# A depthwise convolution on TensorE: both channels of a pair in all 128 partitions, the halo as a second set of rows

**Trace summary.** How to read it: one execution, slowest core, us unless ns; L and a number is a source line. 1 busy time by engine, 2 the same in 40 slices (tenths; PEclk the granted TensorE clock), 3 DMA queues, 4 the chain that set the end, 5 groups by cost and what they waited for, 6 DMA issues and landing times.

```text
span 1280.1 us, 18192 instructions; the slowest of 8 cores (1256.1 to 1280.1 us)
## 1 busy us (share of the span) xinstructions
PE 1012.6 (79%) x6364; PEld 741.1 (58%) x6364; DVE 997.8 (78%) x2055; ACT 721.4 (56%) x756; POOL 560.7 (44%) x534
## 2 busy tenths in 40 slices
PE   3766666666666667667667999999999999999867
PEld 1322232232332223223327998999999999999834
DVE  6876877677777777777785777778888889989896
ACT  3555655555555555565555555556666666666535
POOL 6777877777878778787860000000000000000065
PEclk9888998888899888997998999999999999999989
DMA  6999999999999999999978798886666666667367
GB/s 177 324 309 318 321 317 302 308 298 311 311 307 308 299 309 314 311 317 303 330 275 241 234 265 248 258 271 220 223 223 224 224 223 224 225 222 242 117 232 307
DMA packets 110505, 345.44 MB, mean 270 GB/s; under 512 B 35728, under 2 KB 55376, under 8 KB 102224
## 3 DMA queue, kind: packets, MB, share of 16 engines
q1 hardware_dynamic: 97760, 338.66, 81.0%
q0 software_dynamic: 8192, 4.81, 1.8%
q10 hardware_dynamic: 4464, 0.83, 0.3%
HBM read 228.56 MB, written 115.61 MB: 269 GB/s over the span
## 4 chain that ended last, share of the span: by engine, by line
PE 45%; DMA 39%; DVE 5%; POOL 5%; ACT 3%; issue 3%; SPq 1%; ACTq 0%; POOLq 0%; DVEq 0%
PE psum L490 32%; DMA taps_x_kept_then_mixture<-in_x 31%; PE psum L458 11%; DMA n_conv_then_y_then_x_own<-conv_scratch 6%; POOL taps_x_kept_then_mixture L547 5%; ACT n_conv_then_y_then_x_own L610 1%; DMA taps_x_kept_then_mixture<-in_x_last_col 1%; ACT n_conv_then_y_then_x_own L629 1%; DVE taps_x_kept_then_mixture L866 1%; DVE psum L864 1%; DVE taps_x_kept_then_mixture L826 1%; PE psum L510 0%; PE psum L522 0%; DVE stats L800 0%; ACT taps_x_kept_then_mixture L590 0%
## 5 line engine op out<-in xcount | busy, mean ns | idle before, releaser
L458 PE MATMUL psum<-taps_x_kept_then_mixture 128*64 128x392 f32 x2048 | 427.2, 566 | 215.5 <-POOL taps_x_kept_then_mixture L547 122.5
L490 PE MATMUL psum<-xperts_projection_linear,n_conv_then_y_then_x_own 128*128 128x196 f32 x3136 | 525.7, 330 | 13.0 <-ACT n_conv_then_y_then_x_own L629 12.8
L490 PEld LDWEIGHTS psum<-xperts_projection_linear,n_conv_then_y_then_x_own 128*128 128x128 f32 x3136 | 520.8, 190 | 17.7 <-ACT n_conv_then_y_then_x_own L629 12.4
L458 PEld LDWEIGHTS psum<-taps_x_kept_then_mixture 128*64 128x64 f32 x2048 | 183.1, 155 | 422.0 <-issue 335.1
L547 POOL COPY taps_x_kept_then_mixture<-taps_x_kept_then_mixture 16x1344 f32<-16x1344 f32 x128 | 320.0, 2500 | 122.7 <-DMA taps_x_kept_then_mixture<-in_x 121.5
L714 DVE COPY taps_x_kept_then_mixture<-taps_x_kept_then_mixture 32x2688 f32<-32x2688 f32 x128 | 203.7, 1592 | 149.7 <-DMA taps_x_kept_then_mixture<-in_x 149.5
L590 ACT ACTIVATE taps_x_kept_then_mixture<-taps_x_kept_then_mixture 16x1344 f32<-16x1344 f32 x128 | 169.2, 1322 | 208.9 <-DMA taps_x_kept_then_mixture<-in_x 208.7
L752 DVE BATCH_NORM_STATS2 ept_and_stats_then_x_own<-n_conv_then_y_then_x_own 128x6 f32<-128x392 f32 x512 | 252.3, 555 | 11.5 <-ACT n_conv_then_y_then_x_own L610 7.6
L573 POOL TENSOR_TENSOR ept_and_stats_then_x_own<-ept_and_stats_then_x_own,affine 128x1568 f32<-128x1568 f32 (+2 forms) x5 | 14.2, 2862 | 559.6 <-DVE shift_rest L853 559.6
L629 ACT ACTIVATE n_conv_then_y_then_x_own<-n_conv_then_y_then_x_own,affine 128x1024 f32<-128x1024 f32 (+1 forms) x198 | 232.2, 1220 | 20.6 <-DMA n_conv_then_y_then_x_own<-conv_scratch 20.4
L610 ACT ACTIVATE n_conv_then_y_then_x_own<-psum 128x1568 f32<-128x1568 f32 x128 | 188.7, 1475 | 44.1 <-PE psum L458 37.5
(11 more groups left out here) (112 smaller groups left out, 426.2 us busy)
## 6 DMA issues: line engine op xcount, KB each, us to landing
taps_x_kept_then_mixture<-in_x SPq DMA_DIRECT2D x128, 784.0 KB, 13.8
conv_scratch<-n_conv_then_y_then_x_own SPq DMA_DIRECT2D x128, 688.0 KB, 13.7
n_conv_then_y_then_x_own<-conv_scratch SPq DMA_DIRECT2D x85, 1024.0 KB, 6.6
n_conv_then_y_then_x_own<-conv_of_last_columns SPq DMA_DIRECT2D x12, 1024.0 KB, 5.7
out<-taps_x_kept_then_mixture SPq DMA_DIRECT2D x15, 784.0 KB, 3.8
conv_of_last_columns<-taps_x_kept_then_mixture SPq DMA_DIRECT2D x11, 768.0 KB, 10.6
ept_and_stats_then_x_own<-in_x_own SPq DMA_DIRECT2D x7, 784.0 KB, 6.6
taps_x_kept_then_mixture<-in_x POOLq DMA_DIRECT2D x256, 18.0 KB, 6.5
```

The costliest lines, as they stand in the source:

```text
L458: done = nc.tensor.matmul(psum[p % 2][h * POS:(h + 1) * POS, j * BANK:j * BANK + SUB], taps_at[:, block % 2, 2 * (p % BLOCK_PAIRS) + h, :] ...
L490: done = nc.tensor.matmul(unit_psum(u)[:, t, 0:COLUMNS], y[:, u % CV_SLOTS, g, t * P:(t + 1) * P], weights[:, g, :], start=g == 0, stop=g ...
```

**Timings so far.**

- time, median of 3 (range): 1269.75 us (1267.3 to 1270.65)
- the profiled execution: its time, its span: 1281.88 us, 1280.1 us
- TensorE busy, share of the span: 1012.6 us, 79%
- VectorE, ScalarE, GpSimd busy: 997.8, 721.4, 560.7 us
- device memory read, written: 228.56 MB, 115.61 MB
- chain that ended last, by engine: TensorE 45%, DMA 39%, VectorE 5%, GpSimd 5%
- chain, largest lines: L490 32%, loads of the patches 31%, L458 11%
- spans of the cores: 1256.1 to 1280.1 us

**Task.**

```python
def _batchnorm(x, scale, bias):
    m = jnp.mean(x, axis=(0, 2, 3), keepdims=True)
    v = jnp.var(x, axis=(0, 2, 3), keepdims=True)
    xn = (x - m) * jax.lax.rsqrt(v + EPS)
    return xn * scale[None, :, None, None] + bias[None, :, None, None]
...
# x (32, 256, 56, 56), dw_w (256, 1, 3, 3), 4 experts, 64 gate features, all float32
residual = x
y = jax.lax.conv_general_dilated(x, dw_w, window_strides=(1, 1), padding=((1, 1), (1, 1)), feature_group_count=C, dimension_numbers=('NCHW', 'OIHW', 'NCHW'))
y = jax.nn.relu(_batchnorm(y, bn1_scale, bn1_bias))
q = jnp.einsum('nchw,dc->ndhw', y, proj_w) + proj_b[None, :, None, None]
q_norm2 = jnp.sum(q * q, axis=1)
p_norm2 = jnp.sum(prototypes * prototypes, axis=1)
qp = jnp.einsum('ndhw,ed->nehw', q, prototypes)
dist2 = q_norm2[:, None] + p_norm2[None, :, None, None] - 2.0 * qp
weights = jax.nn.softmax(-jnp.abs(gamma) * dist2, axis=1)
expert_out = jnp.einsum('nchw,eoc->neohw', y, expert_w)
mixed = jnp.einsum('neohw,nehw->nohw', expert_out, weights)
out = jax.nn.relu(_batchnorm(mixed, bn2_scale, bn2_bias) + residual)
```

**Patch.** A patch now lands in all 128 partitions, position by channel, in one set of 1568 columns; its halo stands beside it as a second set of 1568 columns in the same partitions. A convolution of a pair is two matmuls for each column group, both 128 rows by 128 outputs, accumulated in PSUM: first the patch, then the halo. The matrix of taps is therefore 128 x 128 for each of the two sets, with the two channels interleaved, and each block of four pairs (instead of eight) is prepared by two parts of 92 small matmuls (instead of four parts of 16), each read out by three copies (instead of one). ScalarE copies the rows below for both channels in one instruction, VectorE those beside and the last column, which comes in through a small tile, and GpSimd copies the corner from the rows beside, where before it was loaded twice from device memory. The loads of the last row and column are issued behind the store of the pair.

```diff
-TOP = [(r, c) for c in reversed(range(SIDE)) for r in range(HALO)]
+CORNER = [(1, 1), (0, 1), (0, 0), (1, 0)]
 LEFT = [(r, c) for c in range(HALO) for r in range(HALO, SIDE)]
+TOP = [(r, c) for r in range(HALO) for c in reversed(range(HALO, SIDE))]
 INNER = [(r, c) for r in range(HALO, SIDE) for c in range(HALO, SIDE)]
 QUAD = P // 4
-BASE = TOP + LEFT + INNER
-SOURCE = BASE[:QUAD]
-BELOW_AT, BASE_AT, BESIDE_AT = 0, QUAD, 3 * QUAD
-CORNER_FROM, CORNER_AT, CORNER_STEP = len(TOP) - 4, QUAD // 2, 4
-UNUSED = (-1, -1)
-
-
-WINDOW = [(r + SIDE, c) for r, c in TOP] + [UNUSED] * (QUAD - CORNER_AT) + BASE + [(r, c + SIDE) for r, c in SOURCE]
-for _i, (_r, _c) in enumerate(TOP[CORNER_FROM:]):
-    WINDOW[CORNER_AT + _i * CORNER_STEP] = (_r + SIDE, _c + SIDE)
-LAST_ROW = slice(BELOW_AT, BELOW_AT + len(TOP), 2)
-LAST_COL = slice(SOURCE.index((0, 0)), SOURCE.index((SIDE - 1, 0)) + 1)
-BESIDE_LAST_COL = slice(BESIDE_AT + LAST_COL.start, BESIDE_AT + LAST_COL.stop)
-CORNER_LAST_ROW = slice(WINDOW.index((SIDE, SIDE + 1)), QUAD, 2 * CORNER_STEP)
-CORNER_LAST_COL = slice(WINDOW.index((SIDE, SIDE)), QUAD, CORNER_STEP)
-LAST_COL_ROWS = [r for r, c in SOURCE[LAST_COL]] + [r for r, c in WINDOW[CORNER_LAST_COL]]
-_USED = [w for w in WINDOW if w != UNUSED and max(w) < SIDE + HALO]
-assert len(WINDOW) == P and BELOW_AT + len(TOP) == CORNER_AT and len(BASE) == POS
+BASE = CORNER + LEFT + TOP + INNER
+
+
+
+BELOW = [(r + SIDE, c) for r, c in BASE[:QUAD]]
+BESIDE = [(r, c + SIDE) for r, c in BASE[:QUAD // G]]
+AROUND = BELOW + BESIDE + [(r + SIDE, c) for r, c in BESIDE]
+BELOW_ROWS, BESIDE_AT, CORNER_AT = 2 * QUAD, 2 * QUAD, 3 * QUAD
...
+OF_PATCH = POS // ROW_GROUPS
+OF_BOTTOM = HALO * SIDE // ROW_GROUPS
+OF_RIGHT = SIDE - HALO
+PLACED_AT = [0, OF_PATCH, OF_PATCH + OF_BOTTOM]
+PLACED = OF_PATCH + OF_BOTTOM + OF_RIGHT
+
+
+def placed_by(group):
+    bottom = POS - HALO * SIDE + OF_BOTTOM * group
+    return ([(o, BASE) for o in range(OF_PATCH * group, OF_PATCH * (group + 1))]
+            + [(o, AROUND) for o in range(bottom, bottom + OF_BOTTOM)]
+            + [(SIDE * r + SIDE - HALO + group, AROUND) for r in range(OF_RIGHT) if group < HALO])
+
+
+PLACE = PLACED * P + 2
...
+        def copy_part(copy, block, part, half, placed_by_it):
+
+            to = taps_at[:, block % 2]
+            there = psum[half].rearrange("p (g q) -> p g q", q=BANK)[:, :, SUB:SUB + PLACED * BLOCK_PAIRS]
+            there = there.rearrange("p g (n i) -> p i g n", i=BLOCK_PAIRS)
+            bottom = POS - HALO * SIDE
+            copy(to[:, :, 0, part].rearrange("p i (g n) -> p i g n", g=ROW_GROUPS),
+                 there[:, :, :, 0:OF_PATCH]).then_inc(placed_by_it, 1)
+            copy(to[:, :, 1, part, bottom:].rearrange("p i (g n) -> p i g n", g=ROW_GROUPS),
+                 there[:, :, :, PLACED_AT[1]:PLACED_AT[2]]).then_inc(placed_by_it, 1)
+            copy(to[:, :, 1, part, 0:bottom].rearrange("p i (r c) -> p i c r", c=SIDE)[:, :, SIDE - HALO:],
+                 there[:, :, 0:HALO, PLACED_AT[2]:]).then_inc(placed_by_it, 1)
...
-        def load_corner(queue, p):
+                engine.wait_ge(cleared_pool, CLEARS * (p + 1 - X_SLOTS // 2))
+
+        def load_last_corner(queue, p):
             s = p % X_SLOTS
-            for h in range(2):
-                queue.dma_start(x_rows[CORNER_AT:QUAD:CORNER_STEP, s, h * GRID:(h + 1) * GRID - 1, 0:GRID_ROW - N],
-                             x[p, CORNER_FROM:len(TOP), h].rearrange("o (y q) -> o y q", q=GRID_ROW)[:, 1:, N:]
-                             ).then_inc(corner_in[s], 16)
-
-        def load_corner_ends(queue, p):
-
-            s, across = p % X_SLOTS, len(TOP) // 2
-            queue.dma_start(x_ring[CORNER_LAST_ROW, s, :, DOWN:COLS - N], x_last_row[p, across - 2:across, :, N:]).then_inc(halo_in[s], 16)
-            queue.dma_start(x_rows[CORNER_LAST_COL, s, :, GRID_ROW - N:], x_last_col[p, SIDE:]).then_inc(halo_in[s], 16)
+            queue.dma_start(x_ring[LAST_CORNER, s, 1, COLS - N:],
+                            x_last_col[p, SIDE].rearrange("(h y) n -> h y n", h=G)[:, GRID - 1]).then_inc(corner_in[s], 16)
         def load_last(queue, p):
             s = p % X_SLOTS
-            queue.dma_start(x_ring[LAST_ROW, s, :, DOWN:], x_last_row[p]).then_inc(halo_in[s], 16)
-            queue.dma_start(x_rows[BESIDE_LAST_COL, s, :, GRID_ROW - N:], x_last_col[p, 0:SIDE]).then_inc(halo_in[s], 16)
+            for given, rows in LAST_ROWS:
+                queue.dma_start(x_ring[rows, s, 1, DOWN:], x_last_row[p, given].rearrange("c h q -> (c h) q")).then_inc(halo_in[s], 16)
+            queue.dma_start(edge[BESIDE_LAST_COL, s].rearrange("p y n -> p (y n)"),
+                            x_last_col[p, 0:SIDE].rearrange("r (h y) n -> (r h) (y n)", h=G)).then_inc(edge_in[s], 16)
+            queue.dma_start(x_ring[CORNER_LAST_ROW, s, 1, DOWN:COLS - N],
+                            x_last_row[p, ACROSS:, :, N:].rearrange("c h q -> (c h) q")).then_inc(halo_in[s], 16)
...
-                sp.dma_start(x_ring[BASE_AT:BESIDE_AT, p % X_SLOTS], x[p]).then_inc(patch_in[p % X_SLOTS], 16)
+                sp.dma_start(x_ring[:, p % X_SLOTS, 0], x[p].rearrange("o h q -> (o h) q")).then_inc(patch_in[p % X_SLOTS], 16)
...
                 if p + X_SLOTS < PAIRS:
                     sp.wait_ge(conv_done, p + 1)
                     load_patch(p + X_SLOTS)
-                    load_last(sp, p + X_SLOTS)
                 sp.wait_ge(conv_kept, p + 1)
                 sp.dma_start(conv[p], stage[:, p % STAGE_SLOTS, 0:SENT]).then_inc(conv_out[p % STAGE_SLOTS], 16)
+                if p + X_SLOTS < PAIRS:
+                    load_last(sp, p + X_SLOTS)
...
-            def place_part(block, part, half, at):
-
-                for i in range(AT_ONCE):
-                    i, group = divmod(i, ROW_GROUPS)
-                    rows, to = slice(32 * group, 32 * group + GROUP_ROWS), group * BANK + at + i * BLOCK_CH
-                    done = nc.tensor.matmul(psum[half][:, to:to + BLOCK_CH], place[rows, OF_GROUP * part + i, :],
-                                            tap_terms[rows, block * BLOCK_CH:(block + 1) * BLOCK_CH], start=True, stop=True)
+            def place_part(block, part, half):
+
+                for n in range(PLACED):
+                    for group in range(ROW_GROUPS):
+                        if n < len(placed_by(group)):
+                            rows, to = slice(32 * group, 32 * group + GROUP_ROWS), group * BANK + SUB + n * BLOCK_PAIRS
+                            at = 2 + n * P - part
+                            done = nc.tensor.matmul(psum[half][:, to:to + BLOCK_PAIRS],
+                                                    place[rows, at:at + P],
+                                                    tap_terms[rows, block * BLOCK_CH + part:(block + 1) * BLOCK_CH:G],
+                                                    start=True, stop=True)
                 return done
             for part in range(PARTS):
-                half, i = divmod(part, PARTS // 2)
-                done = place_part(0, part, half, i * PART_COLS)
-                if i == PARTS // 2 - 1:
-                    done.then_inc(placed, 1)
-            pe.wait_ge(placed_act, PARTS // 2)
-            pe.wait_ge(placed_dve, PARTS // 2)
+                place_part(0, part, part).then_inc(placed, 1)
+            pe.wait_ge(placed_act, PART_COPIES)
+            pe.wait_ge(placed_dve, PART_COPIES)
...
                     pe.wait_ge(conv_kept, p - 1)
                     if part_with(p - 2):
-                        pe.wait_ge(placed_act, PARTS // 2 + parts_by(p - 2))
+                        pe.wait_ge(placed_act, PART_COPIES * (1 + parts_by(p - 2)))
                 if p % BLOCK_PAIRS == 0:
-                    pe.wait_ge(placed_act, PARTS // 2 + parts_by(p - 1))
-                pe.wait_ge(below_copied, p + 1)
-                pe.wait_ge(below_copied_pool, p + 1)
-                pe.wait_ge(beside_copied, p + 1)
-                pe.wait_ge(halo_in[s], HALO_LOADS * (p // X_SLOTS + 1))
-                pe.wait_ge(corner_in[s], CORNER_LOADS * (p // X_SLOTS + 1))
-                for j in range(COLS // SUB):
-                    for h in range(2):
-                        done = nc.tensor.matmul(psum[p % 2][h * POS:(h + 1) * POS, j * BANK:j * BANK + SUB],
-                                                taps_at[:, block % 2, 2 * (p % BLOCK_PAIRS) + h, :],
-                                                x_ring[:, s, h, j * SUB:(j + 1) * SUB], start=True, stop=True)
+                    pe.wait_ge(placed_act, PART_COPIES * (1 + parts_by(p - 1)))
+                pe.wait_ge(patch_in[s], 16 * (p // X_SLOTS + 1))
+                for a in range(2):
+                    if a == 1:
+                        pe.wait_ge(below_copied, p + 1)
+                        pe.wait_ge(beside_copied, 2 * (p + 1))
+                        pe.wait_ge(corner_copied, p + 1)
+                        pe.wait_ge(halo_in[s], HALO_LOADS * (p // X_SLOTS + 1))
```

(139 more changed lines are left out.)

22 lines of the change are left out of this document (7 added, 15 removed).

**After the run.** Run time went up by 7.9%.

| | before | after |
|---|---|---|
| time, median of four runs (range) | 1270.2 us (1267.3 to 1271.87) | 1370.07 us (1366.89 to 1414.8) |
| the profiled execution: its time, its span | 1281.88 us, 1280.1 us | 1371.47 us, 1369.5 us |

The ratio is 1.0785, 95% interval 1.0756 to 1.0815: the change makes the kernel 100 us slower.

The account below looks back on a forecast made before the run. Transfers bound the first stage before; TensorE would bind it after the change. Wide matmuls 36 us, placing 83, gaps 6 and later start 4 sum to 129 us more, giving 1399 us, range 1375 to 1440.

Parts of the forecast that it names:

- TensorE becomes the limit; a pair goes to 5.34 us, 683 us for all: First stage: sixteen records 128 outputs wide cannot share the array; 128 pairs take 683 us, 36 more than the stage before.
- The placing adds 83 us: First stage, TensorE: the small matmuls that place the taps take 1.3 us a part, 83 us for 64 parts.
- Gaps between pairs, 6 us: First stage, TensorE: idle gaps between pairs were put at 6 us in the sum.
- A later start, 4 us: Before the first pair: a larger placement matrix and more small matmuls delay the start by 4 us.
- The base: First stage of the kernel before: 128 pairs from 20.18 to 666.90 us, taken as 647 us to add to.
- What is removed lies on the transfer side and no longer counts: First stage: dropping corner loads, a shorter VectorE copy and a GpSimd copy gains nothing, as transfers no longer set the pace.
- The clock rises to full: First stage, TensorE: the clock, 0.87 before, should rise to full because the matmuls run back to back.
- The way to a faster kernel: First stage: wide records cost no more than narrow pairs, transfers still bind, 0.3 us a pair goes: 1232 us; faster 0.02.

**Why the time rose by 100 us, and why the forecast was too high.**

**The main cause is the width of the convolution's matmuls.** Before, the two channels of a pair ran as matmuls of 64 outputs side by side in the two halves of the array: sixteen records of 392 columns in 2.85 us. In the change every record is 128 outputs wide and has the array to itself: 5.28 us for the sixteen of a pair, measured with the placing left out. With the width alone changed, in the old layout with the old transfers, the kernel took 1353.8 us instead of 1270 (ratio 1.0649), and its stage on core 0 went from 631 to 708 us. The profile after says the same: TensorE is busy for 160 of 160 us in the middle of the stage, where it was for 110, and no transfer ends a wait of TensorE there. TensorE's time for the convolution has nearly doubled without a gain in results, for half of each 128 x 128 matrix of taps is zero: an output of one channel takes nothing from the rows of the other.

**It turned a stage that was bound by transfers into one bound by TensorE, and so everything else on TensorE came on the path.** The placing is the small matmuls that build the matrices of taps, in parts of 92 behind every second pair. Against 631 us on core 0 before, the changed kernel without placing takes 676 us in the stage, so the wide matmuls as such add 45 us; the placing adds another 64 us, to 740; the stage starts 5 us earlier. 45 + 64 - 5 = 104 us, which is the difference of the spans of core 0 (1256.1 and 1360.1 us). The width alone, in the old layout, added 77 us and not 45, for there the old placing came on the path as well: 60 parts of sixteen small matmuls at 0.34 us, with 0.16 us for each change back to the wide ones, are 30 us. The placing is exposed only because TensorE is the limit: the kernel before with six times its placing took 1272.6 us, no measurable difference.

The Trainium skill, "TensorEngine Tiling (Array Packing)", Theoretical Speedup, gives up to a factor of two for a dimension of at most 64 that is run as two tiles. This kernel's traces agree: 5.50 us for sixteen wide records in the old layout, 2.85 for sixteen narrow ones, a factor of 1.93 that the change gave away.

Now the steps of the forecast, which said 1399 us with a range of 1375 to 1440, against 1370 measured. The mechanism was right; the step that failed is the size of a term of the sum, above all of the placing, put at 83 us where 64 were measured.

- **"TensorE becomes the limit; a pair goes to 5.34 us, 683 us for all."** Right, and nearly right in size. The price was taken from the second stage's records of the same width, 0.167 us for 196 columns; measured were 5.28 us a pair and 676 us, 7 us less.
- **"The placing adds 83 us."** This is the term that failed. A round of up to four small matmuls had been priced at 0.041 to 0.065 us from two rows of the kernel before (64 matmuls in 0.66 us, 16 in 0.26), and 1.3 us a part taken between the two products, for 64 parts; the part takes 0.84 us, 9.1 ns for each of its 92 matmuls, and 62 parts are on the path. The row with sixteen matmuls in 0.26 us held a fixed end: its row in the profile grows to 0.91 us for 92, so 76 more matmuls add 0.65 us, 8.6 ns each, and 0.12 us is left as the constant. The forecast's own two rows had it: 48 more matmuls in 0.40 us are 8.3 ns each, which gives 0.89 us a part and 57 us for 64. Of what the short part saves, some came back as 0.15 to 0.19 us for each change back to the wide matmuls, which the forecast did not have. Together 64 us, 19 less than forecast.
- **"Gaps between pairs, 6 us."** None: TensorE waits for nothing between 200 and 520 us, and three pairs in a row take 16.00 us, that is 5.33 each with the change of shape in it.
- **"A later start, 4 us."** The wrong sign. The placement matrix is larger, but it is loaded ahead of the patches, and VectorE, which splits the taps for the first small matmuls, first clears pieces of 224 columns (0.24 us each) where it cleared pieces of 3136 before (2.67 us each). On core 0 the small matmuls start at 7.5 us instead of 11.7, and the first pair at 14.5 instead of 19.4: 9 us off. How much each of these brings was not tried.
- **The base.** The four terms were 7 + 19 + 6 + 9 = 41 us too high, and 129 - 41 = 88 us is what the two profiled spans differ by (89.4). The times differ by 100: the stage before, 647 us, had been read from the slowest core of an execution that took 1281.88 us, 12 more than the median, while on core 0 the same stage took 631. So the distance to the new stage was some 11 us too short. By luck this error took back 11 us of the 41; the other 30 put the measured time 5 us below the range.
- **"What is removed lies on the transfer side and no longer counts."** Right, and there was something there: with the halo's matmuls left out, the changed kernel took 1249.7 us, 1.6% less than the kernel before, at 4.78 us a pair instead of 4.93 on core 0. It did not get there by having less on TensorE: from 40 to 600 us TensorE was busy for 429 us in it on core 0, and for 380 in the kernel before. How much of the gain the corner copied on chip brings, and how much the patch in 128 partitions, was not tried.
- **"The clock rises to full."** Right: 0.87 before, 1.00 after, in the same stretch. The records of the second stage, from which the price of a pair was taken, ran at 1.00 too, so the price fitted. What the clock was worth in the stage before, where TensorE idled between pairs, no run shows.
- **The way to a faster kernel**, wide records that cost no more than a pair of narrow ones, did not happen: the second stage's rows had spoken against it, and the run with the width alone shows it false.

**What to carry to other kernels.**

Here matmuls of 64 outputs that ran in halves of the array were cheap because they shared it; to merge them into ones of 128 with a block of zeros took 1.85 times TensorE's time (5.28 against 2.85 us), and a stage with TensorE busy for two thirds had no room for that. Small matmuls cost nothing measurable while TensorE had idle time, and their full length and more once it was the limit: price such work at nothing in the one case and in full in the other. For the base of a forecast take the stage from a core and an execution near the median, and get the price of one small instruction from the difference of two runs of unequal length, not from the mean of a short one. And do not take the busy share of the DMA engines for a floor: at a share of 0.91 and 5.79 us a pair the floor would have been 5.27, and with TensorE relieved the same transfers kept 4.78.

**What the runs showed of the hardware.**

Changing between the placing (27 rows by 128, four row groups) and the wide matmuls costs about 0.15 to 0.19 us beyond both: a pair takes 5.46 us behind a part of 92 small matmuls, 5.44 behind one of sixteen (the kernel before with wide matmuls) and 5.28 without any. The Trainium skill, "TensorEngine Tiling (Array Packing)", Key Properties, says that a change of tiling mode drains TensorE; that would fit, though no run here changes the mode by itself.

A copy of GpSimd and one of VectorE that overlap in time cost the later one. In the kernel before, core 0 (timeline: start us, us, engine):

```profile
302.54 1.55 DVE L714 COPY taps_x_kept_then_mixture<-taps_x_kept_then_mixture 32x2688 f32<-32x2688 f32 x1 [1.34 <-DMA taps_x_kept_then_mixture<-in_x]
302.64 2.61 POOL L547 COPY taps_x_kept_then_mixture<-taps_x_kept_then_mixture 16x1344 f32<-16x1344 f32 x1 [1.09 <-DMA taps_x_kept_then_mixture<-in_x]
```

and in the same kernel with wide matmuls, where GpSimd comes first:

```profile
301.66 1.29 POOL L547 COPY taps_x_kept_then_mixture<-taps_x_kept_then_mixture 16x1344 f32<-16x1344 f32 x1
...
302.11 2.26 DVE L714 COPY taps_x_kept_then_mixture<-taps_x_kept_then_mixture 32x2688 f32<-32x2688 f32 x1
```

The same two copies: whichever starts second is longer, GpSimd's 2.61 instead of 1.29 us or VectorE's 2.26 instead of 1.55. It ends 1.16 or 1.42 us after the earlier one has ended, nearly its own length. By the Trainium skill, "SBUF — State Buffer", Terms, the two engines arbitrate for one pair of ports, and the loser is blocked for the whole instruction; the traces agree with that in both orders. In the kernel before this copy of GpSimd ended 62 us of TensorE's waits in 320 us of the stage, on the slowest core; in the changed kernel GpSimd's copy waits for VectorE's and takes 1.30 us for twice the partitions.
